# Later weights and constants, a running maximum, even casts and a second queue in a transformer layer

## What was changed

- GpSimd's queue issues the second weight load of the ring only when x tile 1 is in, and the first values' weights when x tile 2 is in. ScalarE's queue loads the constants cf and uo after tile 1's square root; ScalarE no longer waits for constants before its first tile, and the bias columns are scaled behind tile 1.
- In rows of two parts, the exponential of the first part uses the first part's maximum alone and the second part the running one; a factor exp(m1 - m2) mends the first part in the sum and in the diagonal matrix that the turning multiplies by. The first exponential stands ahead of the evictions of projections.
- The casts go out in 5 of 8 steps rather than 4 of 5.
- The tiles xgT of the experts' rows are loaded from ScalarE's queue (four ahead, behind the activation that follows their buffer's last read) rather than from SyncE's, which keeps the weight loads.

```diff
@@ group_plan
         run(q, g[0])
+        run(q, g[1])
         m0 = len(done)
-        run(q, g[1])
-        if s % 16 >= 8:
-            m0 = len(done)
@@ sync_program, experts
-                if n + 3 < 4 * NST:
-                    m = n + 3
-                    if n >= 1:
-                        eng.wait_ge(pe_h, n)
-                    else:
-                        eng.wait_ge(pe_grp, DONE["PV", 15, 3])
-                    eng.dma_start(out=xgT[m % 4][:], in_=xgtd[m % NST]
-                                  ).then_inc(s_xgt[m % 4], 16)
+                if n:
+                    eng.wait_ge(pe_h, n)
+                else:
+                    eng.wait_ge(pe_grp, DONE["PV", 15, 3])
@@ gpsimd_program
         ring_load(eng, 0)
+        eng.wait_ge(s_x[1], 16)
         ring_load(eng, 1)
+        eng.wait_ge(s_x[2], 16)
...
-            if s >= 3 and s % 5 != 2 and piece < 136:
+            if s >= 3 and s % 8 in (0, 2, 3, 5, 6) and piece < 136:
@@ tensor_program, transposes
-                    dg[row % 3][:], start=True, stop=True)
+                    dg[row % 3][:, (kb // 8) * 128:(kb // 8 + 1) * 128],
+                    start=True, stop=True)
@@ vector_program
-        eng.memset(epsr[:], EPS_RMS)
-        eng.wait_ge(s_cf, 32)
-        eng.tensor_scalar(bc[:, 0:16], bc[:, 0:16], QSCALE, None, ALU.mult
-                          ).then_inc(dv_eps, 1)
+        eng.memset(epsr[:], EPS_RMS).then_inc(dv_eps, 1)
...
+            if i == 0:
+                eng.wait_ge(s_cf, 16)
...
+            if i == 1:
+                eng.wait_ge(s_bc, 16)
+                eng.tensor_scalar(bc[:, 0:16], bc[:, 0:16], QSCALE, None,
+                                  ALU.mult).then_inc(dv_bc, 1)
@@ row_max
-            if s % 16 < 8:
-                eng.reduce_max(nmx[:, s % 3:s % 3 + 1],
-                               pair[pi % 2][:, 0:n], axis=AX.X, negate=True
-                               ).then_inc(dv_nm, 1)
+            k = 2 * (s % 3)
+            if p == 0:
+                eng.reduce_max(nm[:, k:k + 1], pair[pi % 2][:, 0:n],
+                               axis=AX.X, negate=True).then_inc(dv_nm, 1)
             else:
-                eng.reduce_max(nmp[:, p:p + 1], pair[pi % 2][:, 0:n],
-                               axis=AX.X, negate=True).then_inc(dv_pm, 1)
+                eng.reduce_max(nmt[:], pair[pi % 2][:, 0:n], axis=AX.X,
+                               negate=True).then_inc(dv_pm, 1)
+                eng.wait_ge(dv_pm, 8 * (s // 16) + s % 16 - 7)
+                eng.tensor_tensor(nm[:, k + 1:k + 2], nm[:, k:k + 1],
+                                  nmt[:], ALU.min).then_inc(dv_nm, 1)
@@ diagonal, rows of two parts
-                eng.tensor_add(rs[:, 2 * k:2 * k + 1], sm[:, 2 * k:2 * k + 1],
-                               sm[:, 2 * k + 1:2 * k + 2])
+                eng.wait_ge(ac_fac, 8 * (row // 16) + row % 16 - 7)
+                eng.scalar_tensor_tensor(
+                    rs[:, k:k + 1], sm[:, k:k + 1], fac[:, one:one + 1],
+                    sm[:, k + 1:k + 2], ALU.mult, ALU.add)
...
+                eng.tensor_scalar(dg[one][:, 128:256], ident[:],
+                                  rs[:, k + 1:k + 2], None, ALU.mult)
+                eng.tensor_scalar(dg[one][:, 0:128], ident[:],
+                                  rs[:, k + 1:k + 2], fac[:, one:one + 1],
+                                  ALU.mult, ALU.mult).then_inc(dv_dg, 1)
@@ vector_program, the steps
             if s < STEPS and s % 16 >= 8:
                 row_max(s, 1)
-                pm += 2
-                eng.wait_ge(dv_pm, pm)
-                eng.tensor_tensor(nmx[:, s % 3:s % 3 + 1], nmp[:, 0:1],
-                                  nmp[:, 1:2], ALU.min).then_inc(dv_nm, 1)
@@ scalar_program, start
-        eng.dma_start(out=uo[:], in_=dcb[:, 256:512]).then_inc(s_uo, 16)
-        eng.dma_start(out=cf[:], in_=dcf[:]).then_inc(s_cf, 16)
-        eng.dma_start(out=bc[:], in_=dbc[:]).then_inc(s_cf, 16)
+        eng.dma_start(out=bc[:], in_=dbc[:]).then_inc(s_bc, 16)
         eng.wait_ge(dv_eps, 1)
-        eng.wait_ge(s_cf, 32)
...
+            if i == 1:
+                eng.dma_start(out=cf[:], in_=dcf[:]).then_inc(s_cf, 16)
+                eng.dma_start(out=uo[:], in_=dcb[:, 256:512]
+                              ).then_inc(s_uo, 16)
+            if i == 2:
+                eng.wait_ge(dv_bc, 1)
@@ scalar_program, the steps
-            evict(m0)
             if s < STEPS:
-                exps(s)
+                if s >= 3:
+                    eng.wait_ge(pe_tg,
+                                first_tg[s - 3] + ((s - 3) % 16) // 4 + 1)
+                exps(s, 0)
+            evict(m0)
+            if s < STEPS and s % 16 >= 8:
+                exps(s, 1)
+                k = 2 * (s % 3)
+                eng.activation(fac[:, s % 3:s % 3 + 1], nm[:, k:k + 1],
+                               AF.Exp, bias=nm[:, k + 1:k + 2], scale=-1.0
+                               ).then_inc(ac_fac, 1)
@@ scalar_program, experts
+        eng.wait_ge(st_xg[0], 16 * 20)
+        eng.wait_ge(st_xg[1], 16 * 19)
+        eng.dma_start(out=xgT[3][:], in_=xgtd[3]).then_inc(s_xgt[3], 16)
...
+            if n + 4 < 4 * NST:
+                eng.dma_start(out=xgT[n % 4][:], in_=xgtd[(n + 4) % NST]
+                              ).then_inc(s_xgt[n % 4], 16)
```

More of the change, by code:

```diff
@@ L225, in build_program @@
     pvst = [at(f"pvst{i}", 159744 + 1024 * i, 512, BF16) for i in range(2)]
-    dg = [at(f"dg{i}", 161792 + 256 * i, 128, BF16) for i in range(3)]
+    dg = [at(f"dg{i}", 161792 + 512 * i, 256, BF16) for i in range(3)]
     xg = [at(f"xg{i}", 163840 + 4096 * i, 2048, BF16) for i in range(2)]
@@ L283, in build_program @@
     eoff = at("eoff", 210656, 39, I32)
[L284 to L287, removed]
+    nmt = at("nmt", 210816, 1, F32)
+    nm = at("nm", 210848, 6, F32)
+    sm = at("sm", 210880, 6, F32)
+    fac = at("fac", 210912, 3, F32)
+    rs = at("rs", 211264 + 192, 6, F32)
     epsl = at("epsl", 210944, 1, F32)
@@ L362, in build_program @@
     dv_eps = sem("dv_eps")
+    s_bc = sem("s_bc")
+    dv_bc = sem("dv_bc")
     dv_st = sem("dv_st")
@@ L387, in build_program @@
     dv_nm = sem("dv_nm")
+    ac_fac = sem("ac_fac")
     ac_exp = sem("ac_exp")
@@ L1282, in diagonal @@
         def diagonal(row):
-            k = row % 3
+            k = 2 * (row % 3)
             two = row % 16 >= 8
+            one = row % 3
             eng.wait_ge(ac_exp, part_of(row) + (2 if two else 1))
-            src = sm[:, 2 * k:2 * k + 1]
+            src = sm[:, k:k + 1]
             if two:
-                eng.tensor_add(rs[:, 2 * k:2 * k + 1], sm[:, 2 * k:2 * k + 1],
-                               sm[:, 2 * k + 1:2 * k + 2])
+                eng.wait_ge(ac_fac, 8 * (row // 16) + row % 16 - 7)
+                eng.scalar_tensor_tensor(
+                    rs[:, k:k + 1], sm[:, k:k + 1], fac[:, one:one + 1],
+                    sm[:, k + 1:k + 2], ALU.mult, ALU.add)
                 eng.drain()
-                src = rs[:, 2 * k:2 * k + 1]
-            eng.reciprocal(rs[:, 2 * k + 1:2 * k + 2], src
-                           ).then_inc(dv_rs, 1)
+                src = rs[:, k:k + 1]
+            eng.reciprocal(rs[:, k + 1:k + 2], src).then_inc(dv_rs, 1)
             eng.wait_ge(dv_rs, row + 1)
-            eng.tensor_scalar(dg[k][:], ident[:], rs[:, 2 * k + 1:2 * k + 2],
-                              None, ALU.mult).then_inc(dv_dg, 1)
-        pm = 0
+            if two:
+                eng.tensor_scalar(dg[one][:, 128:256], ident[:],
[3 more added lines that the diff above has]
+                                  ALU.mult, ALU.mult).then_inc(dv_dg, 1)
+            else:
+                eng.tensor_scalar(dg[one][:, 0:128], ident[:],
+                                  rs[:, k + 1:k + 2], None, ALU.mult
+                                  ).then_inc(dv_dg, 1)
         for s in range(LAST):
@@ L1523, in scalar_program, with exps @@
         eng.wait_ge(s_xns[1], 16 * 8)
[L1525 to L1537, removed]
+        def exps(s, p):
+            pi = part_of(s) + p
+            lo = p * 1024
+            n = min((s % 16 + 1) * 128, lo + 1024) - lo
+            k = 2 * (s % 3) + p
+            eng.wait_ge(dv_nm, pi + 1)
+            eng.activation(P[s % 3][:, lo:lo + n], pair[pi % 2][:, 0:n],
+                           AF.Exp, bias=nm[:, k:k + 1],
+                           accum_out=sm[:, k:k + 1]).then_inc(ac_exp, 1)
         for s in range(LAST):
@@ L1541, in scalar_program @@
             row = s - 2
-            evict(m0)
-            if s < STEPS:
-                exps(s)
+            if s < STEPS:
+                if s >= 3:
+                    eng.wait_ge(pe_tg,
+                                first_tg[s - 3] + ((s - 3) % 16) // 4 + 1)
+                exps(s, 0)
+            evict(m0)
+            if s < STEPS and s % 16 >= 8:
[4 more added lines that the diff above has]
+                               ).then_inc(ac_fac, 1)
```

## The computation

```python
xn = layernorm(x)
# attention: 16 heads of 128, causal
q, k, v = (xn @ W.T + b for each of Wq, Wk, Wv)
probs = softmax(where(causal, q @ k.T / sqrt(128), -inf))
attn = (probs @ v) @ Wo.T + bo
# experts: top 2 of 8, then a projection and an RMS norm
logits = xn @ router_w + router_b
w = softmax(top2(logits))
h = silu(xn @ expert_w[e] + expert_b[e])      # per token, e in its top 2
out = (sum of w[e] * h[e]) @ proj_w + proj_b
y = xn + out
return x + attn + norm_w * y / rms(y)
```

## Baseline

| what | before |
|---|---|
| time, median of 3 | 2698.34 us (2692.27 to 2705.96) |
| the profiled execution | 2691.03 us |
| its span, slowest core | 2689.5 us |
| spans of the 8 cores | 2649.3 to 2689.5 us |
| TensorE busy | 2213.7 us (82%) |
| VectorE busy | 1274.8 us (47%) |
| ScalarE busy | 859.8 us (32%) |
| granted TensorE clock, mean of core 0 | 0.945 |
| gathers of rows (xg), issue to landing, median | 20.5 us |
| cast pieces (ewb), issue to landing, median | 21.2 us |
| loads of experts' rows (xgT), issue to landing, median | 6.2 us |

### One profiled run, no edit

How to read it: one execution, slowest core, us unless ns; L and a number is a source line. 1 busy time by engine, 2 the same in 40 slices (tenths; PEclk the granted TensorE clock), 3 DMA queues, 4 the chain that set the end, 5 groups by cost and what they waited for, 6 DMA issues and landing times.

```text
span 2689.5 us, 43312 instructions; the slowest of 8 cores (2649.3 to 2689.5 us)
## 1 busy us (share of the span) xinstructions
PE 2213.7 (82%) x12507; PEld 1102.8 (41%) x12754; DVE 1274.8 (47%) x2624; ACT 859.8 (32%) x1624; POOL 325.7 (12%) x323
## 2 busy tenths in 40 slices
PE   2977888768889678898786599797985979999996
PEld 2533444434444344444443244342432434444443
DVE  3575555555556555566666411111111115656655
ACT  3624444434444344444444311111110112222221
POOL 0001111111111111000000000000000004333341
PEclk9989999989999889999998799998998989999998
DMA  9559999999999999614104397978889793444441
GB/s 239 202 89 131 145 148 132 154 139 149 147 147 145 147 136 134 102 20 87 24 9 163 91 315 241 286 237 273 293 249 230 213 295 124 150 143 155 151 147 63
DMA packets 166919, 433.43 MB, mean 161 GB/s; under 512 B 49072, under 2 KB 69168, under 8 KB 162096
## 3 DMA queue, kind: packets, MB, share of 16 engines
q0 software_dynamic: 41328, 152.09, 38.2%
q1 hardware_dynamic: 102192, 257.46, 30.7%
q10 hardware_dynamic: 23184, 21.09, 2.3%
HBM read 470.99 MB, written 145.75 MB: 229 GB/s over the span
## 4 chain that ended last, share of the span: by engine, by line
PE 55%; DMA 18%; DVE 11%; issue 8%; ACT 4%; DVEq 2%; SPq 2%; ACTq 0%; POOL 0%; POOLq 0%
PE pair L1018 9%; DMA xg<-xnd,toki 8%; PE up L1018 8%; PE up L802 8%; DMA xgT<-xgtd 6%; PE pair L1082 5%; PE pair L1045 5%; DVE nmp L1268 5%; PE up L795 4%; PE up L941 4%; PE pair L881 3%; PE up L1082 3%; ACT P L1535 3%; DVE PT L1277 2%; PE up L903 2%
## 5 line engine op out<-in xcount | busy, mean ns | idle before, releaser
L802 PE MATMUL up<-xnT,ring 128*128 128x512 bf16 x1952 | 548.4, 391 | 33.2 <-ACT pvst L1491 29.0
L1535 ACT ACTIVATE P<-pair,nmx 128x1024 bf16<-128x1024 f32 (+7 forms) x384 | 330.2, 863 | 462.0 <-DVE nmx L1313 344.4
L1277 DVE CAST PT<-up 128x512 bf16<-128x512 f32 (+3 forms) x512 | 313.4, 612 | 121.2 <-PE up L903 120.1
L1268 DVE TENSOR_REDUCE nmp<-pair 128x1 f32<-128x1024 f32 (+7 forms) x256 | 253.0, 988 | 180.1 <-PE pair L881 176.4
L1018 PE MATMUL up<-we,xgT 128*128 x1192 | 282.5, 395 | 66.1 <-DMA xgT<-xgtd 62.2
L1018 PE MATMUL pair<-we,xgT 128*128 x1254 | 287.1, 386 | 35.5 <-DMA xgT<-xgtd 32.9
L903 PE MATMUL up<-dg,P 128*128 128x128 bf16 x2176 | 239.1, 229 | 60.0 <-DVE PT L1277 37.0
L881 PE MATMUL pair<-KT,QT 128*128 128x512 bf16 (+3 forms) x631 | 188.4, 364 | 95.3 <-ACT P L1535 80.4
L802 PEld LDWEIGHTS up<-xnT,ring 128*128 128x128 bf16 x2048 | 185.4, 100 | 170.7 <-issue 49.4
L795 PE MATMUL up<-wv_s,xnT 128*128 128x512 bf16 x987 | 246.5, 380 | 8.3 <-ACT pvst L1491 5.2
L903 PEld LDWEIGHTS up<-dg,P 128*128 128x128 bf16 x2176 | 168.6, 102 | 185.1 <-issue 111.7
(11 more groups left out here) (152 smaller groups left out, 2176.0 us busy)
## 6 DMA issues: line engine op xcount, KB each, us to landing
xgT<-xgtd SPq DMA_DIRECT2D x156, 512.0 KB, 6.2
ewb<-ew POOLq DMA_DIRECT2D x120, 512.0 KB, 21.2
we<-ewb SPq DMA_DIRECT2D x120, 512.0 KB, 11.3
xgtd<-xgTb SPq DMA_DIRECT2D x39, 512.0 KB, 17.0
hsd<-hst ACTq DMA_DIRECT2D x156, 128.0 KB, 6.0
xs<-x SPq DMA_DIRECT2D x16, 1024.0 KB, 8.1
xd<-x SPq DMA_DIRECT2D x16, 1024.0 KB, 4.9
out<-xd SPq DMA_DIRECT2D x64, 256.0 KB, 3.2
```

What stands on the lines that cost most here:

```text
L802: mi = eng.matmul(out, ring[u % 3][:, j * 128:(j + 1) * 128], xnT[:, j * 2048 + b * 512:j * 2048 + (b + 1) * 512], start=j == 0, stop=j == 15)
L1268: eng.reduce_max(nmp[:, p:p + 1], pair[pi % 2][:, 0:n], axis=AX.X, negate=True).then_inc(dv_pm, 1)
L1277: eng.tensor_copy(PT3[:, k0:k0 + nb, (row % 4) * 128:(row % 4 + 1) * 128], up[tg % 2].ap().rearrange("p (k t) -> p k t", t=128)[:, 0:nb]). ...
L1535: eng.activation(P[s % 3][:, lo:lo + n], pair[pi % 2][:, 0:n], AF.Exp, bias=nmx[:, s % 3:s % 3 + 1], accum_out=sm[:, k:k + 1]).then_inc(ac ...
```

## Expected

TensorE was taken to bound the kernel, its idle time to be won: 15, 50, 45 plus 5, and 30 us sum to 145 us, taken as 130 us off 2698, giving 2568 us, 8 times in 10 between 2515 and 2635 us.

## On the chip

New time over old: 0.9694, so faster.

| what | before | after |
|---|---|---|
| time, median | 2698.34 us | 2614.79 us |
| ratio after to before, 95% interval | | 0.9694 (0.9618 to 0.977) |
| span of the slowest core | 2689.5 us | 2613.2 us |
| spans of the 8 cores | 2649.3 to 2689.5 us | 2591.1 to 2613.2 us |
| attention, first score to first tile of the experts, mean of 8 cores | 1358.1 us | 1261.6 us |

The ratio stands for some 83 us less. The stage times are those of one profiled execution each, in which the mean span of the cores fell by 71 us (2672.1 to 2601.0 us). The first scores start at the same time as before (157 to 161 us on every core of both). Attention won 96 us, the experts lost 18 us, and the stage behind them lost 8 us.

A forecast was written before the change was run, and what follows sets the result against it.

The forecast's parts named there:

- Start: Start of the kernel: with x alone ahead, the first tile starts some 20 us earlier; counted as 15 us gained.
- Exponentials: Attention: the running maximum frees the first part's score pair earlier, cutting TensorE's 80.4 us wait; counted as 50 us gained.
- bad case: Evictions behind the exponential hold the projections' banks, late weights double the experts' waits: 2715 us; slower by over 0.5%, chance 0.03.
- Gathers and evictions: Attention: fewer casts per step bring DMA load to about 0.78, gathers land sooner; 45 us, plus 5 us for evictions.
- Experts: Experts' stage: rows on their own queue cut 95.1 us of waits, though weights land later; counted as 30 us gained.
- a higher clock: Whole kernel: a higher clock gives some time back; no size of its own.

## Afterwards

### Why the prediction was right in its direction and range, and where it missed

The main cause of the gain is that two waits of TensorE in attention became short. One is the wait for gathered rows: with the weight casts alone put back from 5 of 8 to 4 of 5 steps it goes from 29.6 to 86.9 us on the slowest core, and the kernel from 0.9694 to 0.9956 of the time before. The other is the scores' wait for the exponentials: with one maximum for the whole row and the old order on ScalarE put back it goes from 7.7 to 81.4 us, and the kernel to 0.9883. Attention fell from 1358.1 to 1261.6 us; the whole kernel by 3.1%, about 83 us, as the stages behind attention lost 18 and 8 us. The forecast took off 130 us, at 2568 us with a range to 2635 us; the time came inside the range, 47 us above.

The ratio of the changed kernel is known to 20 us only (0.9618 to 0.977), so what a part is worth by the ratios is given below with what it is worth in attention, in the mean of the 8 cores.

- **Start, forecast 15 us: about 1 us.** This step failed. The forecast shifted the whole stage by what the first tile wins. The first tile did come 18.8 us sooner (its normalised rows at 16.7 us for 35.5 us), but the first scores came at 157 to 161 us as before. The DMA is busy at 0.94 and 0.96 of the first 61 us in either kernel; an x tile took 28.8 us to land, and at 69 us TensorE stood where it had stood. From 61 us on TensorE itself is busy for 94 to 97 of some 98 us, and only the 4 us of work that it did earlier could have moved the end. A wait at the front of a stretch whose DMA is full wasn't worth its length here.
- **Exponentials, forecast 50 us: 51 us measured** as the last part added (0.9883 without it, 0.9694 with it; 51 us in attention too), 31 us when it is the only part. The size is luck in part. The wait fell by 73 us and not 50, and 36 us came up at a place the forecast had only as its bad case: evictions stand behind the first exponential, and the value product waits for the bank. TensorE's waits for VectorE's copies of the turned probabilities grew as well, from 37.0 to 60.2 us. With only the old order put back and the running maximum kept, the kernel took 0.9556 of the time before, 2562 us, and the scores still waited only 9.1 us. So the order was a loss without a return.
- **Gathers and evictions, forecast 50 us: about 70 us measured** (0.9956 without the even casts, 0.9694 with them; 69 us in attention). The mechanism was right: a gather's landing fell from 20.5 to 8.7 us. But this term was mis-sized in three ways. It took the ratio of the casts, 0.625 to 0.8 or 0.78, for the DMA share to come; the share, 0.97 over the first two thirds of attention before, came at 0.90, as shorter steps also bring the casts closer together: one came per 8.1 us, for one per 7.0 us before. It priced the wait at the old speed of the steps: with the maximum in, the old casts cost 86.9 us of this wait on the slowest core, not 67.6 us, and 83.5 us with the maximum alone. And it held nothing for the clock: with the old casts TensorE was busy for 1089.5 us in attention at 0.930, with the even ones for 1071.1 us at 0.945, which is 18 of the 69 us; 49 us are the gathers' wait and 7 us that of the evictions.
- **The two together.** Attention took 1329.6 us with the maximum alone, 1313.0 us with the other parts and no maximum, 1261.6 us with both, from 1358.1 us: 29 and 45 us apart, 96 us together. The maximum alone handed 17 us to the gathers' wait (57.6 to 74.2 us in the mean of the cores), which the even casts then took away.
- **Experts, forecast 30 us gained: 14 us lost by the ratios,** and 16 us in this stage with 7 us more behind it by the stage times. This step failed in its sign. With the rows back on SyncE's queue and all else kept, the kernel took 0.9643 for 0.9694. The forecast had the weights late at changes of column group, as a small deduction. They were (waits of 18 to 20 us for weights), but in place of waits for rows of that length, and the first three groups took 477 to 481 us in all eight kernels. The DMA share is 0.86 to 0.87 there, which fits that the bytes set the time; no run moved fewer bytes. The loss is in the last group, 178 us with the rows on SyncE's queue in three kernels and 190 to 193 us with rows and stores on ScalarE's in four. Past its first 30 us TensorE waited 14.0 us there for rows from SyncE's queue and 28.6 us for rows from ScalarE's. ScalarE stood 63.8 us for its own stores, where it stood 7.6 us with the rows on SyncE's queue, and its program issues the next rows behind that wait. With the last group's stores alone moved to SyncE's queue it took 181.3 us. ScalarE's waits for stores were still 43.8 us, so sharing one queue is shown as the cost of 12 us, the way through ScalarE's wait is argued, and why single stores stay slow is not settled. The stage behind took 505.6 us, 498.4 us with the rows on SyncE's queue and 506.7 us with only the stores moved; its first tile waits 16.8, 6.0 and 18.6 us for its load.

The Trainium skill, "DMA: Bandwidth & Descriptors", "Issuing engines are not separate DMA queues", says that DMAs of all issuing engines run on the same 16 engines and that issuing from several saves only the issue time. The three groups at 477 to 481 us agree with it; the last group shows that the choice of queue can still cost time.

The forecast let a higher clock give some time back, without a size. Over attention it was granted at 0.931 before and 0.945 after in the mean of the cores, a mean between the levels of 2.4 and 1.2 GHz, and TensorE's busy time there fell by 19 us (1089.8 to 1071.1 us) for the same work. It went with the casts: 0.930 with the maximum alone, 0.942 with all but the maximum. Why it was granted higher is open.

### What to carry to other kernels

When a wait is taken out of a pipeline, price the next one at the new speed: a load that is issued per step has less time to land when the steps get shorter, so removing two waits can be worth more than both alone (96 us for 29 and 45 us here), and undoing one part at a time shows it. Changing the order on one engine to serve one wait is a change of its own and is to be timed alone; here a good algorithmic change carried a bad order, which cost 37 us (2614.79 for the 2578 us that 0.9556 of 2698.34 us makes), close to a third of what the kernel gains without it. In two stretches with a busy DMA (a share of 0.94 to 0.96 at the start, 0.86 to 0.87 in the experts' first three groups) another order or another queue moved the name of the wait and not the end of the stretch. In a third, the experts' last group, a share of 0.89 did not keep the choice of queue from costing 15 us. An engine that waits for its own small stores is a doubtful place for large loads: look at what its program issues behind that wait.

### What the runs showed of the hardware

In the experts' last column group a 128 KB store took up to 14.7 us to land when stores stood alone on ScalarE's queue, 38.9 us with the row loads in that queue, and still 35.3 us from SyncE's queue with the rows on ScalarE's; the medians were 6.3, 4.9 and 5.7 us. These are the slowest cores; over all 8 the longest store took 14 to 16 us, 35 to 39 us and 33 to 38 us. That the tail grows and the median does not was not expected.
